# Scaling the heads' results in PSUM and splitting them from there, in a two-layer attention kernel

### What is the reference?

```python
x = x + tanh(g_xattn) * xattn(layernorm(x), ctx)    # 8 heads of 64, context of 384 channels
x = x + tanh(g_ffn) * ffn(layernorm(x))             # 16 heads of 32, gated

# xattn
q, k, v = x @ Wq, context @ Wk, context @ Wv
out = softmax(q @ k.T / 8) @ v
return out @ Wo + bo

# ffn
q, k, v = (heads(x @ W.T + b) for W, b in ((Wq, bq), (Wk, bk), (Wv, bv)))
q = (q / norm(q) + query_embedding) * softplus(temperature)
h = softmax(q @ k.T / sqrt(32)) @ v
gates = softmax(h @ Wr.T + br);  sw = softmax(h @ Ws.T + bs)     # the top 3 of 15 gates are kept
out = h * (2 * sw[0] * sw + 2 * sw[1] * 3 * kept_gates).sum()
return out @ Wp.T + bp
```

### What was edited?

The scaling (`ev`) writes its product back to the accumulator's PSUM bank. The high part is rounded from that bank by ScalarE, and the low part is the bank minus the high part, by VectorE; the bank is free when the low part has been taken (the taker of `PV` is `hsl` and no longer `ev`). In the second layer the bias of v is no longer added to v but here, as a bias per partition, in each reader of the bank. A new item `hr` writes the unrounded result to `h_raw` for the gates' matmuls, and the low part goes to a tile of its own, `h_lo`. `hsl` no longer waits for the gates' matmuls, nor `ev` for the store of the half before; `hs` and, for `hr`, the gates' matmuls of the half before take over these waits. The scheduler's table gets `hr` and a duration of `hsl` for the second layer, and `hsl` is no longer in the set `SHARED`, the items that the scheduler begins only when GpSimd is free. The offsets are as before.

```diff
-                self.add(("ev", h), "dve", b + 0.6, [("sma", h), ("PV", T), ("ev", h - 1), ("hw", h - 1)])
+                self.add(("ev", h), "dve", b + 0.6, [("sma", h), ("PV", T), ("ev", h - 1)])
                 if ph.ffn:
-                    self.add(("gt", h), "pe", b + 1, [("ev", h), ("fb", 0)])
+                    self.add(("hr", h), "act", b + 0.9, [("ev", h), ("gt", h - 1)])
+                    self.add(("gt", h), "pe", b + 1, [("hr", h), ("fb", 0)])
...
-                self.add(("hs", h), "act", b + 1, [("ev", h)])
-                self.add(("hsl", h), "dve", b + 1.2, [("hs", h), ("gt", h)])
+                self.add(("hs", h), "act", b + 1, [("ev", h), ("hr", h), ("hw", h - 1)])
+                self.add(("hsl", h), "dve", b + 1.2, [("hs", h)])
...
-    SHARED = ("hsl", "fl")
+    SHARED = ("fl",)
...
-            return [(("ev", unit[1]), banks)]
+            return [(("hsl", unit[1]), banks)]
...
-                        wait_emptied(pe, ("sm", h))
+                        pe.wait_ge(h_raw_ok, h + 1 - HALVES * B)
                         for t in range(TT // 2):
                             ins = pe.matmul(out[:, t * GC:(t + 1) * GC], h_raw[:, t * P:(t + 1) * P], wg[:, h // 2 % NG, :], start=True, stop=True)
...
-                    elif kind == "hs":
+                    elif kind in ("hr", "hs"):
                         h = it[1]
+                        src, bias = aux[:, o.bank["acc", h], :], bv[:, h // 2 % NG:h // 2 % NG + 1]
...
-                        act.activation(h_hi[:], h_raw[:], ACT.Copy).then_inc(h_hi_ok, 1)
...
+                            act.activation(h_raw[:], src, ACT.Identity, bias=bias).then_inc(h_raw_ok, 1)
+                            continue
...
+                        if ffn:
+                            act.activation(h_hi[:], src, ACT.Identity, bias=bias).then_inc(h_hi_ok, 1)
+                        else:
+                            act.activation(h_hi[:], src, ACT.Copy).then_inc(h_hi_ok, 1)
...
-                        dve.tensor_tensor(v_out[:], src, bv[:], ALU.add).then_inc(emptied["dve"], 1)
+                        dve.tensor_copy(v_out[:], src).then_inc(emptied["dve"], 1)
...
                         dve.wait_ge(h_hi_ok, h + 1)
+                        whole = aux[:, o.bank["acc", h], :]
                         if ffn:
-
-                            wait_full(dve, ("gt", h))
-                        dve.tensor_tensor(h_raw[:].bitcast(F32R), h_raw[:], h_hi[:].bitcast(F32), ALU.subtract).then_inc(h_lo_ok, 1)
+                            ins = dve.scalar_tensor_tensor(h_lo[:], whole, bv[:, h // 2 % NG:h // 2 % NG + 1], h_hi[:].bitcast(F32), ALU.add, ALU.subtract)
+                        else:
+                            ins = dve.tensor_tensor(h_raw[:].bitcast(F32R), whole, h_hi[:].bitcast(F32), ALU.subtract)
+                        ins.then_inc(emptied["dve"], 1)
...
-                        if h:
-
-                            dve.wait_ge(h_stored, 32 * h)
-                        dve.tensor_tensor(h_raw[:], aux[:, o.bank["acc", h], :], rn[:], ALU.mult).then_inc(emptied["dve"], 1)
+                        whole = aux[:, o.bank["acc", h], :]
+                        dve.tensor_tensor(whole, whole, rn[:], ALU.mult).then_inc(emptied["dve"], 1)
```

More of the change, by code:

```diff
@@ L122 @@
     (NG, ("wl", "pq", "pk", "pqa", "pka", "pql", "pkl", "ss", "ssa", "s2", "s3", "s3p", "sd", "mx", "mxr", "mc", "mt", "ml", "md", "vl")),
-    (TT, ("vp", "vpe", "vs", "ol", "op", "ope", "xb", "st", "xq")), (HALVES, ("sm", "sma", "ev", "acc", "gt", "ga", "hs", "hsl", "hw")),
+    (TT, ("vp", "vpe", "vs", "ol", "op", "ope", "xb", "st", "xq")), (HALVES, ("sm", "sma", "ev", "acc", "gt", "ga", "hr", "hs", "hsl", "hw")),
     (TURN, ("S", "ex", "ad", "PV"))) for kind in kinds}
@@ L350 @@
                     "pq": (0.684, 0.885), "pk": (0.684, 0.885), "vp": (0.684, 0.885), "op": (0.684, 0.885)},
[1 row of a table removed]
[1 row of a table added]
                      "pka": (0.485, 0.6), "pka/f": (0.575, 0.68), "pqa": (0.485, 0.6), "pqa/f": (1.15, 1.27), "s3": (1.38, 1.48), "sma": (1.17, 1.26),
                      "ssa": (1.84, 1.93), "tra": (0.49, 0.6), "vpe": (0.5, 0.6), "wh": (2.3, 2.3), "ge": (0.17, 0.26), "ce": (0.5, 0.5)},
-             "dve": {"ev": (2.06, 2.15), "ga": (0.15, 0.23), "hsl": (0.6, 0.69), "lb": (1.96, 2.04), "ln": (3, 3.08), "mc": (0.15, 0.25), "ml": (0.2, 0.28),
+             "dve": {"ev": (2.06, 2.15), "ga": (0.15, 0.23), "hsl": (0.6, 0.69), "hsl/f": (0.66, 0.75), "lb": (1.96, 2.04), "ln": (3, 3.08), "mc": (0.15, 0.25), "ml": (0.2, 0.28),
                      "mxr": (1.135, 1.22), "ope": (0.66, 0.75), "pkl": (0.6, 0.69), "pkl/f": (0.66, 0.75), "pql": (0.6, 0.69), "s2": (2.07, 2.15),
@@ L455 @@
 class Order:
-    TAKER = {"tr": "trl", "pk": "pkl", "pq": "pql", "ss": "s2", "mt": "ml", "sm": "ev", "vp": "vpe", "op": "ope", "gt": "ga", "mx": "mxr", "S": "ex", "PV": "ev"}
+    TAKER = {"tr": "trl", "pk": "pkl", "pq": "pql", "ss": "s2", "mt": "ml", "sm": "ev", "vp": "vpe", "op": "ope", "gt": "ga", "mx": "mxr", "S": "ex", "PV": "hsl"}
     def __init__(self, items, banks):
@@ L539, in attention @@
         xT_lo = sb("xT_lo", [P, NG, N], F32R)
-        qb, sq, qy, more, bv, bo_f, blk, wg, top, glog, gsum, added_f = earlier(
-            ("qb", [P, 2, HALF], F32), ("sq", [P, HALF], F32), ("qy", [P, HALF], F32), ("more", [P, F.NP - X.NP, HALF], F32), ("bv", [P, DM], F32),
+        qb, sq, qy, more, h_lo, bo_f, blk, wg, top, glog, gsum, added_f = earlier(
+            ("qb", [P, 2, HALF], F32), ("sq", [P, HALF], F32), ("qy", [P, HALF], F32), ("more", [P, F.NP - X.NP, HALF], F32), ("h_lo", [P, HALF], F32R),
             ("bo_f", [P, DM], F32), ("blk", [P, P], F32), ("wg", [P, NG, GC], F32), ("top", [P, TT // 2, 8], F32),
@@ L571, in attention @@
         rs = sb("rs", [P, 4, TT])
-        bq, bk = sb("bq", [P, NG]), sb("bk", [P, NG])
+        bq, bk, bv = (sb(name, [P, NG]) for name in ("bq", "bk", "bv"))
         emb, tau, et = sb("emb", [P, NG]), sb("tau", [P, NG]), sb("et", [P, NG])
@@ L619, in attention @@
         rinv_ok = sem("rinv_ok")
-        h_hi_ok, h_lo_ok, biased = sem("h_hi_ok"), sem("h_lo_ok"), sem("biased")
+        h_raw_ok, h_hi_ok, biased = sem("h_raw_ok"), sem("h_hi_ok"), sem("biased")
         gates_in, gates_exp = sem("gates_in"), sem("gates_exp")
@@ L727, in _ @@
                             sp.dma_start(bg[:, t, :], small["bg"].partition_broadcast(P)).then_inc(c_in, 16)
-                        for dst, name in ((bq, "bq"), (bk, "bk"), (emb, "emb")):
+                        for dst, name in ((bq, "bq"), (bk, "bk"), (bv, "bv"), (emb, "emb")):
                             sp.dma_start(dst[:], small[name]).then_inc(c_in, 16)
@@ L735, in _ @@
                         wait_full(sp, *last_of_x)
-                        sp.dma_start(bv[:], small["bv"].partition_broadcast(P)).then_inc(f_in, 16)
                         sp.dma_start(bo_f[:], small["bo_f"].partition_broadcast(P)).then_inc(f_in, 16)
@@ L799, in _ @@
                         j, h = divmod(g, HALVES)
-                        sp.wait_ge(h_lo_ok, g + 1)
+                        wait_emptied(sp, ("acc", g))
                         if j >= 2 and h < 2:
@@ L805, in _ @@
                                 sp.wait_ge(h_loaded[i], 16 * (TT // 2) * (j - 1))
-                        for part, done in enumerate((h_hi[:].bitcast(F32), h_raw[:])):
+                        for part, done in enumerate((h_hi[:].bitcast(F32), h_lo[:].bitcast(F32) if ffn else h_raw[:])):
                             sp.dma_start(h_kept[j % 2, h % 2 * TT // 2:(h % 2 + 1) * TT // 2, :, part, h // 2, :].rearrange("t p c -> p t c"),
@@ L1245, in _ @@
                         act.activation(rn[:], rn[:], ACT.Exp, scale=-1.0).then_inc(rinv_ok, 1)
-                    elif kind == "hs":
+                    elif kind in ("hr", "hs"):
                         h = it[1]
+                        src, bias = aux[:, o.bank["acc", h], :], bv[:, h // 2 % NG:h // 2 % NG + 1]
                         wait_emptied(act, ("sm", h))
-                        act.activation(h_hi[:], h_raw[:], ACT.Copy).then_inc(h_hi_ok, 1)
+                        if kind == "hr":
+                            if h > HALVES * B:
+                                wait_full(act, ("gt", h - 1))
+                            else:
+                                act.wait_ge(h_stored, 32 * h)
+                            act.activation(h_raw[:], src, ACT.Identity, bias=bias).then_inc(h_raw_ok, 1)
+                            continue
+                        if h:
+                            act.wait_ge(h_stored, 32 * h)
+                        if ffn:
+                            act.activation(h_hi[:], src, ACT.Identity, bias=bias).then_inc(h_hi_ok, 1)
+                        else:
+                            act.activation(h_hi[:], src, ACT.Copy).then_inc(h_hi_ok, 1)
                     elif kind == "ge":
@@ L1289, in _ @@
                     elif kind == "ca":
```

(6 more changed lines are left out.)

### What did one profiled run look like?

The page is one execution under the profiler, slowest core; times in us unless marked ns, Lnnn a source line. Parts: engine busy times, 40 slices in busy tenths (PEclk is TensorE's granted clock), DMA queues, the critical chain, the costliest instruction groups (busy, mean ns, idle before and its releaser), DMA issues.

```text
span 4886.8 us, 67578 instructions
## 1 busy us (share of the span) xinstructions
PE 4506.7 (92%) x21568; PEld 2325.8 (48%) x21568; DVE 3069.3 (63%) x3955; ACT 2523.6 (52%) x4577; POOL 3385.7 (69%) x2667
## 2 busy tenths in 40 slices
PE   4699999999999999999899899999998999989985
PEld 3355554555555555555354454544444544435432
DVE  4464646464646464676776767676767767676774
ACT  3253535353535353546556565656556556656562
POOL 1365666676757575667778778687877787877885
PEclk8899999999999999999999999999999999999997
DMA  6456656666666566545344344353534443543522
GB/s 221 111 160 177 177 168 179 179 180 186 160 175 166 159 169 164 157 138 151 91 127 134 83 132 134 89 154 104 139 100 118 130 134 84 145 121 89 154 70 78
DMA packets 516173, 682.50 MB, mean 140 GB/s; under 512 B 42608, under 2 KB 371824, under 8 KB 506608
## 3 DMA queue, kind: packets, MB, share of 16 engines
q1 hardware_dynamic: 515824, 678.18, 49.9%
HBM read 323.83 MB, written 150.99 MB: 97 GB/s over the span
## 4 chain that ended last, share of the span: by engine, by line
PE 76%; issue 7%; DVE 6%; ACT 4%; DMA 3%; POOL 1%; SPq 1%; ACTq 0%; POOLq 0%; DVEq 0%
PE aux L947 26%; PE aux L1039 19%; PE aux L1053 17%; PE aux L1021 7%; PE aux L1065 3%; DVE nm L1378 3%; ACT probs L1237 2%; DVE h_raw L1401 2%; SPq L836 1%; PE aux L991 1%; PE aux L1073 1%; POOL added_f L926 1%; PE aux L967 1%; ACT more L1237 1%; DMA raw<-in_ctxT 1%
## 5 line engine op out<-in xcount | busy, mean ns | idle before, releaser
L926 POOL TENSOR_TENSOR added<-added,probs 128x512 f32<-128x512 f32 x1433 | 1823.6, 1305 | 751.2 <-PE aux L1053 496.7
L1378 DVE TENSOR_REDUCE nm<-aux 128x2 f32<-128x1024 f32 x1536 | 1808.8, 1220 | 842.2 <-PE aux L1021 841.1
L1237 ACT ACTIVATE probs<-aux 128x512 f32<-128x512 f32 x2151 | 1190.9, 597 | 1141.8 <-PE aux L1039 1092.3
L1039 PE MATMUL aux<-stack 128*128 128x512 f32 x4096 | 1409.6, 437 | 103.8 <-ACT probs L1237 50.3
L1039 PEld LDWEIGHTS aux<-stack 128*128 128x128 f32 x4096 | 707.3, 191 | 950.0 <-issue 324.5
L1053 PE MATMUL aux<-probs,v 128*32 128x512 f32 (+1 forms) x4302 | 983.9, 628 | 0.0
L926 POOL TENSOR_TENSOR added_f<-added_f,probs 128x512 f32<-128x512 f32 x537 | 677.4, 1293 | 194.7 <-PE aux L1053 180.6
L947 PE MATMUL aux<-xT_hi,wqk 128*128 128x512 f32 x1536 | 562.0, 415 | 13.5 <-DVE mrow L1393 4.6
L1021 PE MATMUL aux<-ck_hi,cq_hi 32*128 32x512 f32 (+1 forms) x3072 | 460.1, 491 | 112.6 <-DVE nm L1378 90.8
L1021 PEld LDWEIGHTS aux<-ck_hi,cq_hi 32*128 32x128 f32 (+1 forms) x3072 | 182.1, 188 | 549.6 <-issue 529.5
L947 PE MATMUL aux<-wvo,parts 128*128 128x512 f32 x1536 | 409.0, 403 | 35.0 <-issue 35.0
(11 more groups left out here) (129 smaller groups left out, 4355.6 us busy)
## 6 DMA issues: line engine op xcount, KB each, us to landing
wqk<-w_split SPq DMA_DIRECT2D x256, 256.0 KB, 3.7
wvo<-w_split SPq DMA_DIRECT2D x64, 1024.0 KB, 7.3
parts<-h_kept SPq DMA_DIRECT2D x128, 512.0 KB, 4.0
stack<-cq_hi SPq DMA_DIRECT2D x128, 256.0 KB, 5.7
stack<-ck_hi SPq DMA_DIRECT2D x128, 256.0 KB, 6.0
v_kept<-v_out SPq DMA_DIRECT2D x128, 256.0 KB, 2.7
v<-v_kept SPq DMA_DIRECT2D x64, 512.0 KB, 5.3
h_kept<-h_hi SPq DMA_DIRECT2D x128, 256.0 KB, 2.4
```

Source lines behind the costliest of these rows:

```text
L926: pool.tensor_tensor(onto, onto, exp_buffer(T, e), ALU.add).then_inc(added_ok, 1)
L1039: ins = pe.matmul(out, stack[:, g % 2, e * ph.SLOTS + ks, jt * P:(jt + 1) * P], stack[:, g % 2, e * ph.SLOTS + qs, n * HALF:(n + 1) * HALF ...
L1237: act.activation(exp_buffer(T, e), aux[:, o.bank["S", T, e], :], ACT.Exp, scale=ph.SCALE).then_inc(probs_ok, 1)
L1378: dve.tensor_reduce(nm[:, half, first:first + 2 * TT - t:TT], aux[:, b:b + 2, :], axis=AX.X, op=ALU.max, negate=True).then_inc(emptied["dv ...
```

### How fast was the old version?

| | |
|---|---|
| time, median of 3 | 4856.84 us (4849.66 to 4885.29) |
| profiled execution | 4888.63 us, span 4886.8 us |
| PE busy | 4506.7 us (92%) |
| DVE busy | 3069.3 us (63%) |
| ACT busy | 2523.6 us (52%) |
| POOL busy | 3385.7 us (69%) |
| ACT pass L1237, 128x512 out of PSUM | 597 ns mean |
| L1401 on the chain that ended last | 1.6% of the span |
| granted TensorE clock, whole run | 0.97 of full speed |
| granted clock, 2660 to 2720 us | 0.89 |

### What did the forecast say?

The prediction took TensorE, busy 92% of the span, as the bound. Stalls removed would win 28 + 35 = 63 us and costs take back 12, so -51 us, giving 4806 us with a range of 4765 to 4850.

### Faster or slower?

The kernel needs nearly the same time, 0.35% less.

The changed kernel takes 4840.88 us (median of 20, 4824.67 to 4853.1) against 4856.36 us (median of 20, 4834.02 to 4885.29): ratio 0.9965, 95% interval 0.995 to 0.998. It is 0.35% faster. The profiled execution has a span of 4849.4 us against 4886.8.

The account below looks back on a forecast made before the run.

Parts of the forecast that it names:

- the 12 us for all costs of the change: Whole kernel: bank held some 2 us longer per half, extra ScalarE pass, gates 0.7 us later, reordered list; 12 us lost.
- TensorE is the bound and VectorE counts only where TensorE runs dry: Whole kernel: TensorE is busy 92% of the span; most of the 202 us taken off VectorE is off the path.
- The low parts' pass, with both inputs in SBUF, can stand for as long as GpSimd adds without a gap: VectorE's low-part pass: mean 2269 ns, long instances during unbroken GpSimd adds; about 0.7 us each when reading PSUM.
- The stalls cost TensorE 63 us, 28 at the end and 35 before: TensorE's waits behind long passes: 28 us won in the last halves, 35 us earlier on maxima waits, together 63 us.
- the prediction's net sum: Whole kernel: 63 us won less 12 us of costs, a sum of -51 us.
- The strongest way to the other side: PSUM banks: longer hold starves maxima, 128 halves lose 0.9 us each, 115 us, about 4909 us; slower by over 1%: 0.09.

### Why was the prediction right in its cause and wrong in its size?

The prediction was 4806 us with a range of 4765 to 4850; the time is 4840.88. The direction and the cause of the gain were right. The gain was forecast at 1% and is 0.35%. The step that failed is the 12 us for all costs of the change, and in it the order of the list: it alone cost 48 us.

- **TensorE is the bound and VectorE counts only where TensorE runs dry.** Borne out. VectorE lost 194.7 us of busy time and the kernel 15.5 us.
- **The low parts' pass, with both inputs in SBUF, can stand for as long as GpSimd adds without a gap; with one input in PSUM it costs 0.7 us.** Right. It went from 290.4 to 91.5 us over its 128 instances, and with both inputs put back into SBUF in the second layer, with nothing else changed, the kernel took 4971.22 us. The Trainium skill, "SBUF — State Buffer", section "Who interferes with whom", says that a VectorE instruction with two SBUF inputs contends with a GpSimd instruction that reads SBUF, and that one with at most one SBUF input does not, outside some modes. The traces agree: at most 752 ns in the second layer with one 128x512 input in SBUF, up to 35.3 us with two.
- **The stalls cost TensorE 63 us, 28 at the end and 35 before.** Right at the end, where the last two halves take 31.2 us less; for the rest the size is not shown. In the traces the span behind the first layer fell by 71.5 us, and the first layer had a gain of its own: with the order of its list put back it is 19.7 us shorter than before the change. The kernel with that order is 65.7 us faster than the one before (4793.15 against 4858.83), where the prediction's net sum was 51. That is near, but it is a difference of two terms, and both may be larger. The scheduler's own table, in which no stall lasts longer than one GpSimd item, makes the part behind the first layer 40 us longer with the change (2588 against 2548 us); with the hold and the extra ScalarE pass taken out of it again, it is 2542 us. An estimate from these numbers is 40 + 71.5, some 110 us, won on the stalls there and some 40 us spent again. No run separates the two, so that the net came out near may be luck.
- **The longer hold of the bank, one more ScalarE pass, later gates and a list ordered anew cost 12 us together.** This is the step that failed, and in it one part, the order. The bank is held 2.3 us longer in the first layer and 3.0 in the second, from the end of the scaling, near the 2 us assumed. On the chip that costs the first layer nothing to be seen: with the hold kept and the order put back, no half but the first batch's third (2.3 us) is more than 1.2 us longer than before. But the table from which the scheduler orders the items has the last maxima ready some 3 us later, about when x lands there, and so it puts the layer norm's statistics ahead of them. It does this 15 of the 16 times that half a batch of x is loaded during the first layer, where the kernel before does it once. (The scheduler of the kernel before does so 15 times with the longer hold alone, and 8 times with the pass freed from GpSimd alone.) On the chip x lands 4.83 us after VectorE has come to the statistics. The engines take their lists in order, so the maxima stand behind the statistics, and the exponentials behind ScalarE's part of the norm; TensorE waits 3.46 us and then runs at a granted clock of 0.69 over 7.5 us, where it was 1.00. With the statistics alone put back behind the maxima, in the first layer only, the changed kernel took 4793.15 us instead of 4840.88: this order costs 48 us, four times the whole term. The same order given to the kernel before, with no bank held longer, made its first layer 34 us longer and the whole 4896.35 us against 4858.83. That accounts for the loss of the third half of each batch; the fifth lost clearly only in the changed kernel, where the order comes together with the rest of the change (16.2 us over eight batches, against 1.3 with the order alone), and which part of the change it needs was not tested.
- **The strongest way to the other side, that the hold starves the maxima of banks.** It did not happen on the chip: the waits for the maxima fell from 90.8 to 21.2 us. It happened in the scheduler's table, as said above, and came out as an order.

So the main cause of the measured 0.35% is two effects of opposite sign: some 65 us won net, as VectorE no longer waits for GpSimd, and 48 us lost to a list in which work that waits for a DMA stands ahead of work that TensorE waits for. The 65 us are what is left of the gain after the hold, the extra pass, the gates and the new list in the second layer; what these cost there was not measured by itself.

### What carries over to other kernels?

Where a scheduler orders the work from a table, each change of a duration or a dependency can give a new order, and the new order has a price of its own. Here a bank held 2.3 us longer cost the first layer nothing by itself, and the new order cost 48 us. Compare the two lists on each engine, and look first for an item that waits for a DMA and has moved ahead of one that the busiest engine needs. Cut both traces at the same milestone of each tile (here a half): equal halves drop out, and the few that differ point to the place, where a total of 0.35% said nothing.

A VectorE pass with both inputs in SBUF can take, in place of 0.7 us, as long as GpSimd's work beside it runs on: here 14 of 128 took 7.6 to 35.3 us. If one input already lies in PSUM, take it from there.

### What did the runs show of the hardware?

The long instances cover many GpSimd instructions and not one. In the kernel before, the pass that began at 4738.09 us ended at 4773.39. GpSimd's last adds ahead of its first gap, and the one after it:

```profile
4764.22 8.61 POOL L926 TENSOR_TENSOR added<-added,probs 128x512 f32<-128x512 f32 x7
4780.76 2.50 POOL L926 TENSOR_TENSOR added<-added,more 128x512 f32<-128x512 f32 x2 [7.92 <-ACT more L1237]
```

The adds ended at 4772.83 us, and the pass ended 0.56 us later. Until then some 28 adds of about 1.24 us each had gone ahead of it (34.7 us). The Trainium skill, "SBUF — State Buffer", section "Summary: rules for kernel authors", says that where VectorE has two SBUF inputs and GpSimd's instruction reads SBUF, the one issued second waits until the first has finished. The trace shows a wait over many instructions: VectorE need not get its turn between two GpSimd instructions that follow without a gap.

There are two kinds of instances. In the kernel before 114 of the 128 took at most 1.97 us, many of them between two adds without a gap (the median of all was 1185 ns). The other 14 took 7.6 us or more, none lies between, and each of them ended about 0.55 us after the last add ahead of a GpSimd gap of over 3 us. So a pass gets in at one of the next two ends of an add or it waits for a real gap. What decides it, the runs don't show. The same item of the same list, the pass of the last batch's seventh half, took 25.12 us in one execution and 1.74 in an execution of the kernel before with the statistics moved ahead in its first layer; GpSimd's add beside it had 1.28 and 1.19 us left to run when the pass began.
